# A two-layer decoder: expert results of layer 0 collected inside linear attention, those of layer 1 written straight to the output

## The chip, the cores and the metric

One core of one Trainium2 chip runs the whole program. The metric is the device time of one execution in microseconds (us); lower is better. The engines are TensorE (PE; weight loads PEld), VectorE (DVE), ScalarE (ACT), GpSimd (POOL) and SyncE (SP, which here only issues DMAs).

## What is computed

x has 16 batch rows (NB) of 112 tokens (S) with 256 features (D), all float32; a context of 16 x 375 x 128 is read by both cross attentions. Each sublayer adds to x what it makes of the normalised x:

```python
x = x + line_attention(layernorm(x))          # layer 0, causal
x = x + cross_attention(layernorm(x), ctx)
x = x + moe(layernorm(x))                     # 8 experts, two per token, softmax weights
x = x + linear_attention(layernorm(x))        # layer 1
x = x + cross_attention(layernorm(x), ctx)
x = x + moe(layernorm(x))                     # 8 experts, one per token, weight = softmax probability

def linear_attention(h):
    q, k, v, gate = h @ Wq.T, h @ Wk.T, h @ Wv.T, h @ Wg.T      # 8 heads of 32
    q, k = rope(q), rope(k)
    num = scale * q @ (k.T @ v) + v.sum(axis=tokens)            # per head
    den = scale * q @ k.sum(axis=tokens) + S
    o = num / den + conv5(v) + lepe_b                           # five taps along the tokens, per feature
    return (o * gate) @ Wo.T

def moe(h):                                                     # for every chosen expert e of a token
    return sum(weight[e] * (relu(h @ W1[e] + b1[e]) @ W2[e] + b2[e]) for e in chosen)
```

## The kernel before, in words

x stays in SBUF as 16 blocks of 112 x 256, one for each batch row. The stages follow one another with a barrier and a clearing of semaphores between them (`Phase.close`): line attention, cross attention, route, experts, combine for layer 0, then linear attention, cross attention, route, experts, combine for layer 1. Inside a stage every engine has its own list of instructions, written out by hand in the order in which they run; semaphores join the lists. There is no scheduler.

`route` (L1450) ranks the tokens by expert in one long chain of small VectorE instructions (each waits for the one before, `link`). It makes tiles of 128 places, 35 in layer 0 and 21 in layer 1, with the row of xn that each place reads and the row of ys that it writes. Places without a token get spare rows behind the real ones. It also makes `wt`, the weight of each expert for each token, which TensorE turns and ScalarE copies to `g.wtT`. POOL starts the weights of the first two tiles.

`experts` (from L1650) runs a tile at a time. POOL gathers 128 rows of the normalised x (1024 B each) and W1 and W2 of the tile's expert (one row of 8224 and one of 8192 B for each partition) two tiles ahead, with four slots. TensorE does 16 matmuls for the hidden layer (L1747) and 8 for y (L1758); ScalarE and VectorE share the relu; VectorE copies y out of PSUM; POOL scatters it to the rows of ys in DRAM (L1702).

`combine` (L1822) loads ys with SP in blocks of four batch rows (L1896, 448 KB a transfer, eight in layer 0, four in layer 1). TensorE makes the weighted biases from `g.wtT` and `g.b2`. In layer 0 ScalarE scales the first expert's rows (L1848), POOL adds them to x, VectorE scales the second's and adds the bias (L1863), adds to x (L1870) and takes the row statistics. In layer 1 there is one expert's row, and SP stores x to the output row by row.

`linear_attention` (L1109) handles one batch row t in each step, spread over four steps. TensorE: q and k (L1166), k times v (L1185), the turn of q, v and gate together (L1174), the turn of the gated o (L1225), the convolution as ten matmuls with diagonal tap matrices (L1207), numerators and denominators in one bank, with a second matmul that adds the sum of v (L1216, L1217), the turn of the next x (L1159), the turn of v (L1199), the out product (L1232). VectorE: denominators and division (L1342 to L1349), addition of the output to x (L1366), rope (L1327, L1330), convolution and gate (L1356, L1362), masking of kv (L1338), the next normalised row (L179), statistics (L1370, L1372). POOL adds the two rope parts (L1405) and a bias row, behind a first block in which it makes row scales for all 16 rows; ScalarE copies from PSUM.

The loop that sets the order of VectorE's list before:

```python
for t in range(NB + 3):
    if on(t - 2): divide(t - 2)
    if on(t - 3): add_out(t - 3)
    if on(t):     rope(t)
    if on(t - 2): add_conv(t - 2); gate_row(t - 2)
    if on(t - 1): mask_kv(t - 1)
    if on(t + 1): normed_row(t + 1)
    if on(t - 3): row_stats(t - 3)
```

## Time and profile before

| what | value |
| --- | --- |
| median of three runs | 1533.31 us (1509.91 to 1537.43) |
| profiled execution | 1531.19 us, span of its core 1529.5 us |
| TensorE busy | 1360.6 us, 89% of the span |
| VectorE busy | 689.8 us, 45% |
| ScalarE busy | 531.4 us, 35% |
| POOL busy | 461.9 us, 30% |
| stages, us from the span's start | line attention to 152, cross attention to 497, route to 523, experts to 786, combine to 820, linear attention to 986, cross attention to 1320, route to 1338, experts to 1499, combine to 1529.5 |

The trace gives for each instruction its start and duration on its engine, in us from the start of the span. A window view adds up busy time in a stretch; a timeline lists instructions in order of time, runs of the same one drawn together, with the idle time before them and what ended it in square brackets. L1166 is line 1166 of the kernel before.

### The profile page before, as it was taken

The page shows a single profiled execution, that of the slowest core. Times are in us where ns is not written, and L with a number is a line of the kernel's source. Part 1 is how long each engine was busy: PE and PEld are TensorE (multiplying, and loading weights), DVE is VectorE, ACT ScalarE, POOL GpSimd, SP SyncE. Part 2 cuts the span into 40 slices and gives each one's busy share as a digit, 9 for nine tenths or more (in the row PEclk, how much of TensorE's full clock was granted, in tenths as well). Part 3 has the DMA queues.
Part 4 walks back from the last instruction along what each step waited for, and adds up shares of the span by engine and source line. Part 5 has one row for each costly group of instructions (what it writes and reads, how often), then busy time and mean ns, then how long its engine had stood idle before and what let it go on. Part 6 is the DMA issues. An engine that isn't in the chain of part 4 may idle for free. (4 is left out here: it accounts for less than half of the span.)

```text
span 1529.5 us, 34716 instructions
## 1 busy us (share of the span) xinstructions
PE 1360.6 (89%) x13764; PEld 1063.5 (70%) x13764; DVE 689.8 (45%) x1661; ACT 531.4 (35%) x1158; POOL 461.9 (30%) x631
## 2 busy tenths in 40 slices
PE   5997999999998399999975999799999999589995
PEld 3665467777777399999963666556777776489993
DVE  4774345555551622222226555535555553412223
ACT  2785145555552122222211222115555554212220
POOL 5993300100000256665634222300000000156640
PEclk9998599999996599999986999869999999789996
DMA  6000011111110488999850000011111110368983
GB/s 232 2 2 1 22 29 40 37 40 37 35 30 10 174 283 324 328 323 328 325 164 13 1 1 1 7 23 35 35 35 38 40 40 17 120 246 316 325 296 103
DMA packets 60627, 170.56 MB, mean 112 GB/s; under 512 B 18523, under 2 KB 41675, under 8 KB 46028
## 3 DMA queue, kind: packets, MB, share of 16 engines
q0 software_dynamic: 21504, 132.36, 24.2%
q1 hardware_dynamic: 38988, 36.30, 9.1%
q8 instruction: 97, 1.59, 0.4%
q14 instruction: 38, 0.31, 0.1%
HBM read 139.37 MB, written 12.85 MB: 100 GB/s over the span
## 5 line engine op out<-in xcount | busy, mean ns | idle before, releaser
L985 DVE TENSOR_REDUCE xa_mx<-xa_ps_s 112x2 f32<-112x750 f32 x256 | 240.9, 941 | 242.1 <-PE xa_ps_s L696 238.6
L902 ACT ACTIVATE xa_p<-xa_ps_p 125x672 f32<-125x672 f32 x256 | 187.2, 731 | 232.3 <-PE xa_ps_p L702 232.3
L702 PEld LDWEIGHTS xa_ps_p<-xa_qT,xa_kT 32*125 32x125 f32 x3072 | 195.4, 187 | 92.6 <-ACT xa_p L902 62.9
L702 PE MATMUL xa_ps_p<-xa_qT,xa_kT 32*125 32x112 f32 x3072 | 238.8, 287 | 21.9 <-DVE xa_mx L985 10.4
L696 PE MATMUL xa_ps_s<-xa_kT,xa_qT 32*112 32x375 f32 x1024 | 239.1, 544 | 3.1 <-DVE xa_mx L985 3.1
L1747 PEld LDWEIGHTS ex_ps_h<-ex_xT,ew_w 128*128 128x128 f32 x1792 | 212.4, 195 | 4.8 <-issue 2.0
L1747 PE MATMUL ex_ps_h<-ex_xT,ew_w 128*128 128x128 f32 x1792 | 212.9, 278 | 1.3 <-ACT ex_xT L1777 1.3
L1758 PE MATMUL ex_ps_y<-ew_w,ex_hT 128*128 128x256 f32 x896 | 202.7, 379 | 0.0
L1758 PEld LDWEIGHTS ex_ps_y<-ew_w,ex_hT 128*128 128x128 f32 x896 | 165.9, 190 | 20.2
L1781 ACT ACTIVATE ex_hT<-ex_ps_h,ew_w 128x128 f32<-128x128 f32 x224 | 70.1, 364 | 281.2 <-PE ex_ps_h L1747 281.2
L1793 DVE TENSOR_SCALAR ex_hT<-ex_ps_h,ew_w 128x128 f32<-128x128 f32 x224 | 68.2, 346 | 158.1 <-PE ex_ps_h L1747 158.1
L1100 POOL TENSOR_SCALAR rstd<-mv 112x1 f32<-112x1 f32 x32 | 7.1, 222 | 423.1 <-DVE mv L1025 423.1
L1801 DVE COPY ex_y<-ex_ps_y 128x256 f32<-128x256 f32 x56 | 23.8, 425 | 173.3 <-PE ex_ps_y L1758 173.3
L742 PE MATMUL xa_ps_o<-xa_p,xa_v 125*17 125x112 f32 x3072 | 101.3, 266 | 0.0
L573 POOL TENSOR_TENSOR line_inv<-line_ss,nhalf 112x32 f32<-112x32 f32 x16 | 87.6, 5477 | 9.4 <-DVE line_ss L478 9.3
L696 PEld LDWEIGHTS xa_ps_s<-xa_kT,xa_qT 32*112 32x112 f32 x1024 | 73.0, 177 | 13.5 <-issue 6.9
L742 PEld LDWEIGHTS xa_ps_o<-xa_p,xa_v 125*17 125x17 f32 x3072 | 67.7, 99 | 14.4 <-issue 0.9
L774 PE MATMUL xa_ps_k<-cT,wk_x 128*128 128x375 f32 x128 | 61.7, 566 | 15.2 <-DVE lg L1048 10.9
L1105 POOL TENSOR_TENSOR x<-x,crow 112x256 f32<-112x256 f32 x16 | 11.6, 726 | 190.1 <-DVE xa_xn L179 190.1
L1686 POOL DMA_INDIRECT ex_xg<-xn,ex_now x56 | 55.8, 996 | 22.9 <-issue 21.1
L1702 POOL DMA_INDIRECT ys<-ex_y,ex_to x56 | 56.6, 1011 | 9.0 <-issue 7.7
L913 ACT ACTIVATE xa_kU<-xa_ps_k,bk_x 128x375 f32<-128x375 f32 x64 | 36.7, 574 | 47.9 <-PE xa_ps_k L774 47.8
(306 smaller groups left out, 2007.2 us busy)
## 6 DMA issues: line engine op xcount, KB each, us to landing
xa_kT<-xa_kU SPq DMA_DIRECT2D x128, 93.8 KB, 2.2
cb_yg<-ys SPq DMA_DIRECT2D x12, 448.0 KB, 8.1
xa_qT<-xa_qU SPq DMA_DIRECT2D x64, 56.0 KB
xn<-xa_x SPq DMA_DIRECT2D x32, 112.0 KB, 2.1
cT<-in_ctxT SPq DMA_DIRECT2D x4, 750.0 KB, 8.3
xa_qT<-xa_nmT SPq DMA_DIRECT2D x128, 1.8 KB
x<-in_x SPq DMA_DIRECT2D x4, 448.0 KB, 5.5
out_x<-x SPq DMA_DIRECT2D x16, 112.0 KB
```

The source lines that it names most:

```text
L573: pool.tensor_tensor(inv[:, b % 2], ss[:, b % 2], g.nhalf[:, :], ALU.pow).then_inc(inv_done, 1)
L696: return pe.matmul(bsc[0:S, i, 0:CL], qT[r:r + 32, b % RB, n, :], kT[r:r + 32, b % RB, n, :], start=True, stop=True)
L702: return pe.matmul(bp[0:CT, i, c * S:(c + 1) * S], kT[r:r + 32, b % RB, n, c * CT:(c + 1) * CT], qT[r:r + 32, b % RB, n, :], start=True, s ...
L742: last = pe.matmul(bo[32 * j:32 * j + HD + 1, n * S:(n + 1) * S], vb[:, b % VB, c, 4 * n + j, :], p[slot % 4][:, j % 2, c * S:(c + 1) * S] ...
L774: pe.matmul(bk[:, 0:CL], g.wk_x[:, layer, m * P:(m + 1) * P], g.cT[:, b, :], start=True, stop=True).then_inc(k_made, 1)
L902: act.activation(p[slot % 4][:, :, :], bp[0:CT, :, 0:NC3 * S], ACT.Exp).then_inc(exped, 1)
L985: dve.tensor_reduce(mx[:, b % 2, j:j + 2, n], bsc[0:S, :, 0:CL], AX, ALU.max).then_inc(maxed, 1)
L1702: pool.indirect_dma_start(y_dram, bass.IndirectOffsetOnAxis(ap=to[:, slot, :], axis=0), y[:, slot % 2, :], None) \
L1747: last = pe.matmul(bh[k][:, (j % 2) * SLOTS:(j % 2 + 1) * SLOTS], w[:, u, (1 - c) * FF + j * P:(1 - c) * FF + (j + 1) * P], xT[:, 1 - c, : ...
L1758: last = pe.matmul(by[u % 2][:, 0:D], hT[:, u % 2, j, :], w[:, u, 2 * FF + FJ + j * D:2 * FF + FJ + (j + 1) * D], start=(j == 0), stop=(j ...
L1781: last = act.activation(hT[:, u % 2, 2 * k + i, :], bh[k][:, i * SLOTS:(i + 1) * SLOTS], ACT.Relu, bias=bias(u, 2 * k + i))
L1793: last = dve.tensor_scalar(hT[:, u % 2, 2 * k + i, :], bh[k][:, i * SLOTS:(i + 1) * SLOTS], bias(u, 2 * k + i), 0.0, ALU.add, ALU.max)
```

## The change

*Combine.* It goes in both layers, and with it `g.b2`, `g.wtT`, the matrix `wt` of the routes with its 16 turns, and the load of b2. The second bias, repeated for 128 partitions, stands behind W2 in DRAM (rows of 9216 instead of 8192 B), and is loaded with it.

*Layer 0.* VectorE adds the bias row while it takes y out of PSUM (`tensor_tensor` in place of `tensor_copy`). Linear attention loads ys in pairs of rows (16 DMAs of 224 KB) and collects row by row inside its loop: ScalarE scales the first expert's row (`weigh`), POOL adds it to x (`base`), VectorE adds the second's and takes statistics (`collect`), POOL makes the row's scale and shift (`row_scale`), ScalarE normalises (`normed_row`).

*Linear attention, turned.* v and gate are made with features on the partitions (eight matmuls of 112 columns); v is made a second time with tokens on the partitions (two of 256) for k times v. The five taps run on turned v: the middle one with its bias on ScalarE (`vT_copy`), the other four on VectorE (`side_taps`). Numerators come out turned, the denominators in a small product of their own; VectorE inverts them, ScalarE widens them to 32 columns a head, TensorE turns that (`inverse_spread`), VectorE multiplies (`divide`). The gated o is turned already. VectorE, not POOL, adds the rope parts.

*Layer 1.* The rows in DRAM that the experts gather become 513 floats: normalised x, x, and the gate weight. The second cross attention stores x there with a second DMA a row; the route stores the 1792 weights with one DMA of single floats. VectorE prepares y as bias times weight plus x (`base_rows`) and adds the weighed PSUM (`add_rows`); POOL scatters that to the output itself, with rows beyond the last token dropped.

```diff
@@ linear_attention(nc, g) -> linear_attention(nc, g, y_dram): TensorE
-            def convolution(b):
-                pe.wait_ge(vT_copied, b + 1)
-                reused(pe, conv_added, b)
-                for m in range(2):
-                    for n in range(TAPS):
-                        last = pe.matmul(bc[0:S, m * P:(m + 1) * P], vT[:, m, n:n + S], taps[:, m, n, :],
-                                         start=(n == 0), stop=(n == TAPS - 1))
...
+            def turned_values_gates(b):
+                reused(pe, conv_based, b)
+                reused(pe, g_copied, b)
+                for r in range(2):
+                    for m in range(2):
+                        for c in range(2):
+                            last = pe.matmul(bvg[:, (2 * r + m) * S:(2 * r + m + 1) * S], g.w_l1[:, c, 2 + r, m * P:(m + 1) * P],
+                                             xT[:, c, :], start=(c == 0), stop=(c == 1))
...
             def out_product(b):
-                pe.wait_ge(o_t, b + 1)
+                pe.wait_ge(gated, b + 1)
...
@@ the same, ScalarE
+            def weigh(b):
+                if b % 2 == 0:
+                    act.wait_ge(y_in[b // 2], 32)
+                act.activation(yg[:, b, 0, :], yg[:, b, 0, :], ACT.Copy, scale=g.wtop[:, 0, b:b + 1]).then_inc(scaled, 1)
...
+            for b in range(3):
+                weigh(b)
+            normed_row(0)
+            weigh(3)
+            normed_row(1)
             x_copy(0)
             for t in range(NB + 2):
+                if on(t - 2):
+                    num_copy(t - 2)
+                    widen(t - 2)
                 if on(t - 1):
+                    sums_copy(t - 1)
                     q_copy(t - 1)
                 if on(t):
                     v_copy(t)
+                    vT_copy(t)
                     g_copy(t)
...
                 if on(t + 1):
                     x_copy(t + 1)
+                if on(t + 2):
+                    normed_row(t + 2)
+                if on(t + 4):
+                    weigh(t + 4)
@@ the same, VectorE
+            def side_taps(b):
+                dve.wait_ge(vT_copied, b + 1)
+                dve.wait_ge(conv_based, b + 1)
+                for i, n in enumerate(SIDE):
...
+                    for m in range(2):
+                        dve.scalar_tensor_tensor(conv[:, b % 2, m, lo:hi], vT[:, b % 2, m, lo + d:hi + d], g.lepe[:, m, n:n + 1],
+                                                 conv[:, b % 2, m, lo:hi], ALU.mult, ALU.add).then_inc(conv_sum, 1)
...
+            def collect(b):
+                if b % 2 == 0:
+                    dve.wait_ge(y_in[b // 2], 32)
+                dve.wait_ge(x_based, b + 1)
+                dve.scalar_tensor_tensor(g.x[:, b, :], yg[:, b, 1, :], g.wtop[:, 1, b:b + 1], g.x[:, b, :],
+                                         ALU.mult, ALU.add).then_inc(y_summed, 1)
...
@@ the same, GpSimd and SyncE
+            def base(b):
+                pool.wait_ge(scaled, b + 1)
+                pool.tensor_tensor(g.x[:, b, :], g.x[:, b, :], yg[:, b, 0, :], ALU.add).then_inc(x_based, 1)
+
+            def row_scale(b):
+                pool.wait_ge(y_stats, 2 * b + 2)
...
+            for b in range(3, NB):
+                base(b)
+                row_scale(b - 1)
...
+            for n in range(LOADS):
+                for k in range(2):
+                    rows = y_dram[(1 + k * NB + 2 * n) * S:(3 + k * NB + 2 * n) * S]
+                    sp.dma_start(yg[:, 2 * n:2 * n + 2, k, :], rows.rearrange("(b t) d -> t b d", t=S)).then_inc(y_in[n], 16)
@@ cross_attention, SyncE
-                sp.dma_start(xn_dram[b * S:(b + 1) * S, :], x2[:, b % 4, :]).then_inc(x2_stored[b % 4], 16)
+                sp.dma_start(xn_dram[b * S:(b + 1) * S, 0:D], x2[:, b % 4, :]).then_inc(x2_stored[b % 4], 16)
+                if layer == 1:
+                    sp.dma_start(xn_dram[b * S:(b + 1) * S, D:2 * D], g.x[:, b, :]).then_inc(x_stored, 16)
@@ route
-            pe.wait_ge(weighed, 1)
-            for b in range(NB):
-                last = pe.transpose(bw[b // 4][0:NE, (b % 4) * S:(b % 4 + 1) * S], wt[:, b, :], g.ident[0:S, 0:S])
...
+        if layer == 1:
+            @block.sync
+            def _(sp):
+                sp.wait_ge(weighed, 1)
+                sp.dma_start(xn_dram[:, 2 * D:2 * D + 1].rearrange("(b t) o -> t b o", b=NB),
+                             g.wtop[:, 0, :].unsqueeze(2), allow_slow_non_contiguous=True).then_inc(stored, 16)
+                sp.wait_ge(stored, 16)
@@ experts
-    xg = ph.sb("xg", [P, NW, D])
+    xg = ph.sb("xg", [P, NW, D + layer * (D + 1)])
...
+                    reused(pool, y_copied, m - 1)
                     gather(m + 2, (u + 2) % NW)
...
+            def base_rows(m, u, loads):
+                dve.wait_ge(x_in[u], 16 * loads)
+                dve.wait_ge(w2_in[u], 16 * loads)
+                dve.scalar_tensor_tensor(y[:, u % 2, :], w[:, u, W2_ROW:W_ROW], xg[:, u, 2 * D:2 * D + 1], xg[:, u, D:2 * D],
+                                         ALU.mult, ALU.add).then_inc(y_based, 1)
+
+            def add_rows(m, u):
+                dve.wait_ge(y_made, m + 1)
+                dve.wait_ge(y_based, m + 1)
+                dve.scalar_tensor_tensor(y[:, u % 2, :], by[u % 2][:, 0:D], xg[:, u, 2 * D:2 * D + 1], y[:, u % 2, :],
+                                         ALU.mult, ALU.add).then_inc(y_copied, 1)
@@ decoder
-            combine(nc, g, layer, top, y_dram[layer], out if layer == 1 else None)
@@ layout
-        out[f"experts{l}b"] = w2
+        b2 = np.repeat(a[f"L{l}_ffn_b2"], P, axis=0)
+        out[f"experts{l}b"] = np.concatenate([w2, b2], axis=1)
```

This is VectorE's list in linear attention, one step in the steady part of before (`lin_ps_c` is the convolution's bank, `lin_ps_nd` that of numerators and denominators, `lin_og` the gated row):

```order
L1342 TENSOR_SCALAR lin_inv<-lin_ps_nd 112x8
L1344 TENSOR_TENSOR lin_inv<-lin_inv,lin_ps_nd 112x8
L1346 RECIPROCAL lin_inv<-lin_inv 112x8
L1349 TENSOR_TENSOR lin_o<-lin_ps_nd,lin_inv 112x256
L1366 TENSOR_TENSOR x<-x,lin_ps_o 112x256
L1327 TENSOR_TENSOR lin_t<-lin_ps_qk,rope 112x512
L1330 TENSOR_TENSOR lin_t<-lin_ps_qk,rope 112x16x16 x2
L1356 TENSOR_TENSOR lin_o<-lin_o,lin_ps_c 112x256
L1362 TENSOR_TENSOR lin_og<-lin_o,lin_gate 112x256
L1338 TENSOR_TENSOR lin_kv<-lin_ps_kv,lin_mask 128x272
L179 TENSOR_SCALAR lin_xn<-x,mv,rstd 112x256
L1370 BN_STATS lin_stats<-x 112x6
```

Of these the copy out of the convolution's bank, the division by a widened inverse in one instruction and the normalising (L179) go from VectorE or change their form.

The same step of the change begins with the inverse, the collecting of row t+3, the addition of the output and the rope (`lin_yg` are the loaded expert results, `lin_den` the denominators):

```order
L1395 TENSOR_SCALAR lin_den<-lin_ps_kv 112x8
L1399 RECIPROCAL lin_inv<-lin_den 112x8
L1429 SCALAR_TENSOR_TENSOR x<-lin_yg,wtop,x 112x256
L1432 BN_STATS lin_first_stats<-x 112x6
L1434 BN_AGGR mv<-lin_first_stats 112x2
L1417 TENSOR_TENSOR x<-x,lin_ps_o 112x256
L1362 TENSOR_TENSOR lin_t<-lin_ps_qk,rope 112x512
L1365 TENSOR_TENSOR lin_t<-lin_ps_qk,rope 112x16x16 x2
L1369 TENSOR_TENSOR lin_qk<-lin_t 112x512
```

The collecting and the rope sum (L1369) have come to VectorE, and the rope now stands behind the inverse and the collecting.

The step's second part on VectorE has the masks, the division, convolution and gate, the taps and the statistics (`lin_numv` are the numerators with the sum of v, `lin_conv` the convolution's sum):

```order
L1376 TENSOR_TENSOR lin_kd<-lin_ps_kv,lin_heads 128x8
L1378 TENSOR_TENSOR lin_kv<-lin_ps_kv,lin_mask 128x256
L1404 TENSOR_TENSOR lin_o<-lin_numv,lin_ps_nd 128x224
L1409 TENSOR_TENSOR lin_o<-lin_o,lin_conv 128x224
L1413 TENSOR_TENSOR lin_oT<-lin_o,lin_gate 128x224
L1390 SCALAR_TENSOR_TENSOR lin_conv<-lin_vT,lepe,lin_conv 128x110 x2
L1390 SCALAR_TENSOR_TENSOR lin_conv<-lin_vT,lepe,lin_conv 128x111 x4
L1390 SCALAR_TENSOR_TENSOR lin_conv<-lin_vT,lepe,lin_conv 128x110 x2
L1421 BN_STATS lin_stats<-x 112x6
```

The eight tap instructions of 110 and 111 columns are new, and stand behind the gate of the row before; the division stands behind the masks instead of at the step's start.

This is TensorE's list in linear attention, one step of before, in which the numerators' pair L1216 and L1217 stands twice (`lin_ps_vg` is the bank of v and gate, `lin_ps_a` that of the turned x and o):

```order
L1166 MATMUL lin_ps_qk<-w_l,lin_xT 112x512 x2
L1185 MATMUL lin_ps_kv<-lin_v,lin_qk 128x136 x2
L1192 MATMUL lin_ps_t<-ident,lin_qk 128x112 x2
L1174 MATMUL lin_ps_vg<-w_l,lin_xT 112x512 x2
L1225 MATMUL lin_ps_a<-ident,lin_og 128x112 x2
L1207 MATMUL lin_ps_c<-lin_taps,lin_vT 112x128 x10
L1216 MATMUL lin_ps_nd<-lin_kv,lin_qT 112x136
L1217 MATMUL lin_ps_nd<-lin_v,ones 112x128
...
L1159 MATMUL lin_ps_a<-ident,lin_xn 128x112 x2
L1199 MATMUL lin_ps_t<-ident,lin_v 128x112 x2
L1232 MATMUL lin_ps_o<-wo_l,lin_oT 112x256 x2
```

Ten tap matmuls, the turns of v and o and the products of ones with v stand here and nowhere in the change.

TensorE's step of the change is this (`lin_wide` are the widened inverses, `lin_kd` the masked key sums):

```order
L1182 MATMUL lin_ps_qk<-w_l,lin_xT 112x512 x2
L1238 MATMUL lin_ps_nd<-ident,lin_wide 128x112 x2
L1211 MATMUL lin_ps_kv<-lin_v,lin_qk 128x129 x2
L1214 MATMUL lin_ps_kv<-ones,lin_v 128x1 x2
L1221 MATMUL lin_ps_t<-ident,lin_qk 128x112 x2
L1189 MATMUL lin_ps_v<-w_l,lin_xT 112x256 x2
L1198 MATMUL lin_ps_vg<-lin_xT,w_l 128x112 x8
L1175 MATMUL lin_ps_a<-ident,lin_xn 128x112 x2
L1246 MATMUL lin_ps_o<-wo_l,lin_oT 112x256 x2
L1229 MATMUL lin_ps_kv<-lin_kd,lin_qT 112x4 x2
L1231 MATMUL lin_ps_nd<-lin_qT,lin_kv 128x112 x2
```

The turned inverse has come to stand behind the query-key product and eight matmuls make v and gate turned; the out product, which waited for ScalarE's copy of the turned o, stands ahead of the numerators and waits for VectorE's gate.

## Rows read from the trace of the kernel before

**Rows 1.** windows: length, busy (count) per engine, TensorE clock, DMA share, GB/s
```profile
0.00:152.00 152.00, 127.36 (x1478) 84.03 (x1478) 97.54 (x327) 92.76 (x178) 106.48 (x51) 0.95 0.18 60
...
1320.00:1338.00 18.00, 4.84 (x36) 3.41 (x36) 13.80 (x56) 2.12 (x5) 4.45 (x7) 0.59 0.64 234
...
828.00:970.00 142.00, 131.66 (x757) 92.98 (x756) 80.21 (x201) 29.98 (x91) 30.54 (x30) 1.00 0.00 1
...
560.00:748.00 188.00, 188.00 (x1299) 177.26 (x1299) 42.70 (x130) 42.44 (x130) 114.32 (x182) 1.00 0.90 323
...
1368.00:1469.00 101.00, 101.00 (x698) 95.22 (x697) 22.60 (x70) 22.89 (x70) 61.41 (x97) 1.00 0.91 326
```

**Rows 2.** timeline 782 to 832: start, us, engine, line, operation, output<-input, shapes, [idle]
```profile
784.22 0.99 POOL L1702 DMA_INDIRECT ys<-ex_y,ex_to  x1
790.86 6.17 SPq L1896 DMA_DIRECT2D cb_yg<-ys  x8
...
796.28 1.71 ACT L1848 ACTIVATE cb_yg<-cb_yg,wtop 112x256 f32<-112x256 f32 x4 [16.61 <-DMA cb_yg<-ys]
...
802.42 0.83 DVE L1870 TENSOR_TENSOR x<-x,cb_yg 112x256 f32<-112x256 f32 x1
...
824.06 3.75 PE L1166 MATMUL lin_ps_qk<-w_l,lin_xT 128*112 128x512 f32 x4 [0.45 <-ACT lin_xT L1267]
```

**Rows 3.** timeline 895 to 916, one row of linear attention
```profile
895.59 0.17 DVE L1342 TENSOR_SCALAR lin_inv<-lin_ps_nd 112x8 f32<-112x8 f32 x1 [2.37 <-PE lin_ps_nd L1217]
...
895.79 0.16 DVE L1344 TENSOR_TENSOR lin_inv<-lin_inv,lin_ps_nd 112x8 f32<-112x8 f32 x1
...
896.67 1.88 PE L1166 MATMUL lin_ps_qk<-w_l,lin_xT 128*112 128x512 f32 x4
...
898.59 0.69 DVE L1327 TENSOR_TENSOR lin_t<-lin_ps_qk,rope 112x512 f32<-112x512 f32 x1 [1.29 <-PE lin_ps_qk L1166]
...
899.20 0.74 DVE L1330 TENSOR_TENSOR lin_t<-lin_ps_qk,rope 112x256 f32<-112x256 f32 x2
...
900.02 1.27 POOL L1405 TENSOR_TENSOR lin_qk<-lin_t 112x512 f32<-112x512 f32 x1 [2.57 <-DVE lin_t L1330]
900.31 1.26 DVE L1362 TENSOR_TENSOR lin_og<-lin_o,lin_gate 112x256 f32<-112x256 f32 x1
...
901.87 2.35 PE L1207 MATMUL lin_ps_c<-lin_taps,lin_vT 128*112 128x128 f32 x20
...
905.16 0.17 DVE L1342 TENSOR_SCALAR lin_inv<-lin_ps_nd 112x8 f32<-112x8 f32 x1 [2.37 <-PE lin_ps_nd L1217]
```

**Rows 4.** timeline 966 to 987, end of linear attention
```profile
985.23 0.18 DVE L1372 BATCH_NORM_AGGREGATE mv<-lin_stats 112x2 f32<-112x6 f32 x1
```

**Rows 5.** timeline 70 to 80, line attention, VectorE beside POOL
```profile
68.53 5.50 POOL L573 TENSOR_TENSOR line_inv<-line_ss,nhalf 112x32 f32<-112x32 f32 x1 [0.90 <-DVE line_ss L478]
...
73.54 0.25 DVE L469 TENSOR_TENSOR line_m<-line_pts 112x96 f32<-112x96 f32 x1
...
74.00 0.78 POOL L570 TENSOR_TENSOR x<-x,crow 112x256 f32<-112x256 f32 x1
...
74.22 0.77 DVE L473 TENSOR_TENSOR line_sq<-line_line 112x192 f32<-112x192 f32 x1
```

**Rows 6.** timeline 496.5 to 546, route of layer 0
```profile
499.87 0.29 DVE L1567 SCALAR_TENSOR_TENSOR rt_lg<-rt_oh,lg 112x128 f32<-112x128 f32 x1
```

**Rows 7.** timeline 1310 to 1356, last row of the second cross attention
```profile
1311.49 0.57 POOL L1102 TENSOR_TENSOR rstd<-rstd,nhalf 112x1 f32<-112x1 f32 x1
```

**Rows 8.** timeline 1490 to 1530, border after layer 1
```profile
1498.46 0.99 POOL L1702 DMA_INDIRECT ys<-ex_y,ex_to  x1
1508.48 1.92 SPq L1896 DMA_DIRECT2D cb_yg<-ys  x4
...
1525.25 0.75 DVE L1870 TENSOR_TENSOR x<-x,cb_yg 112x256 f32<-112x256 f32 x2
```

**Rows 9.** page part 3, DMA queue: packets, MB, share of 16 engines
```profile
q1 hardware_dynamic: 38988, 36.30, 9.1%
```

More of the change, by code:

```diff
@@ L1113, in linear_attention @@
     HM = MH // 2
-    VW = P + 2 * HM
+    VW = P + 2
+    SIDE = [n for n in range(TAPS) if n != PAD]
+    LOADS = NB // 2
+    yg = ph.sb("yg", [S, NB, 2, D])
+    first_stats = ph.sb("first_stats", [S, 2, 6])
     xn = ph.sb("xn", [S, 2, D])
@@ L1233, in out_product @@
                 last.then_inc(out_made, 1)
-            pe.wait_ge(taps_set, 2 * (TAPS + 1))
-            for m in range(2):
-                last = pe.matmul(bo[0:S, m * P:(m + 1) * P], g.ones[:, 0:S], taps[:, m, TAPS, :], start=True, stop=True)
-            last.then_inc(lift_made, 1)
             x_turn(0)
@@ L1291, in o_copy, with num_copy @@
-            def o_copy(b):
-                act.wait_ge(o_turned, b + 1)
-                reused(act, out_made, b)
-                act.activation(flat(oT[:, :, :]), ba[:, 2 * S:4 * S], ACT.Copy).then_inc(o_t, 1)
+                act.activation(flat(gate[:, b % 3]), bvg[:, 2 * S:4 * S], ACT.Copy).then_inc(g_copied, 1)
+            def num_copy(b):
+                act.wait_ge(num_made, b + 1)
+                reused(act, divided, b)
+                for m in range(2):
+                    last = act.activation(numv[:, m, :], bnd[:, m * S:(m + 1) * S], ACT.Identity, bias=sums[:, b % 2, m:m + 1])
+                last.then_inc(num_copied, 1)
```

435 lines of the change are left out of this document (190 added, 245 removed).

## The prediction, made before the changed kernel ran

> **What bounds the kernel now.** I read the page first (its slices show where TensorE and the DMA engines work), then the windows cut at the stage borders, then the timeline at each border that the change touches, last the timeline of one row inside linear attention.
>
> The windows [rows 1] show three kinds of stage. In both expert stages TensorE is busy all the time (188.00 of 188 us from 560, 101.00 of 101 from 1368, granted clock 1.00), with the DMA engines at 0.90 and 0.91 beside it. In the loop of linear attention TensorE is busy 131.66 of 142 us at clock 1.00, VectorE 80.21: TensorE bounds it. At a border like the layer-1 route (1320 to 1338) TensorE does 4.84 us in 18, at clock 0.59: there a chain of small steps is the time.
>
> The combine of layer 0 is such a border [rows 2]. Its first load is issued at 790.86, ScalarE scales the first row at 796.28, 5.4 us later, VectorE then goes through 16 rows, and linear attention's first query-key matmul starts at 824.06: 33.2 us between, TensorE all but idle. The border after layer 1 [rows 8] is the same: the last scatter is issued at 1498.46, the loads of the combine at 1508.48, the last addition ends at 1526.0, the span at 1529.5. So 21.0 us of the span follow the start of the second combine.
>
> One row of linear attention lasts 9.57 us, 895.59 to 905.16 [rows 3]. The loop from 824.06 to the last statistics at 985.41 [rows 4] is 161.35 us, that is 15 x 9.57 and 17.8 for filling and draining.
>
> **The change, part by part.**
>
> *Border of layer 0.* The combine goes; linear attention loads pairs of rows (224 KB a transfer instead of 448) and collects row by row. The first matmul then waits for this chain: the first pair (between 2.7, half of 5.4, and 5.4; I take 3.9, since part of it is a latency), scaling a row 0.5 (four took 1.71) [rows 2], POOL's base addition 0.75 (0.78 for the same form) [rows 5], then on VectorE a scalar-tensor-tensor behind POOL's second base addition (0.83, as the blocked addition) [rows 2], statistics 0.42 and 0.2: 1.5. POOL's row scale: 0.57 for the power of one column [rows 7] and three more small ones of about 0.2, with gaps 1.5. ScalarE's list has the second normalised row ahead of the first copy of xT, so POOL's third base addition (0.75) and second row scale (1.5) stand in the chain too. Normalising 0.45, copy and turn 0.6. Sum 11.4 us against 33.2: 21.8 saved. What is late next is no longer a load: pairs come every 1.6 us at that rate, a row takes five times as long.
>
> *The loop.* TensorE loses the ten tap matmuls (10 x 128 columns, 2.35 us a row) [rows 3] and the products of ones with v, and turns v and o no more. In columns of full matmuls a row had 4640 (1024 qk, 1024 v and gate, 1280 taps, 272 kv, 528 numerators, 512 out) and gets 3426 (1024 qk, 512 v, 896 turned v and gate, 258 kv, 224 numerators, 512 out). At 1.84 ns a column (1.88 us for 1024) [rows 3] that is 8.5 and 6.3 us. Six transposes and four matmuls with 1 or 4 columns add 1.0, bounded by 0.5 and 1.6: TensorE 7.3 us a row.
>
> VectorE takes over the taps (eight instructions of 112 columns), the rope sum and the collecting. Durations: 0.25 for 96 columns [rows 5] and 0.69 for 512 [rows 3] give 0.15 us and 1.06 ns a column, so 0.42 for 256; the scalar-tensor-tensor of 128 columns took 0.29 [rows 6], the small ones 0.17. A row: inverse 0.37, collect 0.43 + 0.42 + 0.18, addition of the output 0.42, rope 0.69 + 2 x 0.42 and its sum 0.69, masks 0.17 + 0.42, division, convolution and gate 3 x 0.39, taps 8 x 0.28, statistics 0.42 + 0.18. Sum 8.6 us. An instruction that depends on nothing just before starts 0.08 early (512 columns last 0.69, the next starts after 0.61), one that depends starts 0.03 late (0.17, next after 0.20) [rows 3]: 15 x 0.08 off, 10 x 0.03 on: 7.7 us. So VectorE becomes the bound, with TensorE 0.4 behind. In VectorE's order the rope waits for a matmul made a step ahead, the division for a turned inverse whose chain (inverse, widening on ScalarE, turn) has 3 us of other VectorE work beside it; on TensorE the out product waits for the gate, at about 5.5 of 7.7, with 1.5 us of work behind it. I find no wait that closes a longer circle, and take 8.0 for what is left over. 15 x (9.57 - 8.0) = 23.6 saved; the bounds are TensorE's 7.3 (34 saved) and no gain at all.
>
> *POOL's lock.* The gate's product took 1.26 us beside POOL's 1.27 [rows 3], and the squares (both inputs in SBUF) ended 0.21 us after POOL's 0.78 [rows 5]; under POOL's 5.50 us power, an instruction with both inputs in SBUF took 0.25. Thus the wide addition blocks them, the small ones hardly. The new loop has 13 such instructions a row, and one wide addition of 0.75 on POOL. ScalarE releases it last in its step, which by the sums above falls on statistics and inverse, which are not held. I take 0.1 of the 0.3 over 7.7 for it; if it falls on the taps, 0.75 x 15 = 11 us. The Trainium skill (SBUF — State Buffer, Who interferes with whom) says that a VectorE instruction with two SBUF inputs and a GpSimd one that reads SBUF exclude each other for a whole instruction. Read for every POOL instruction it would add POOL's 1.9 us to VectorE's row, which is the first rival; the 5.50 us power in the rows speaks against that reading.
>
> *Border of layer 1.* The combine goes. The last scatter's closing stays (10.0 us to the next block) [rows 8], and what follows it to the program's end, which before follows the output's stores, lies between 0 and the 3.5 us from the last addition (1526.0) to 1529.5; I take 0.8, as no store is waited for. The span ends near 1509.3 instead of 1529.5: 20.2 saved. Bounds: 17 if the scatter into the output lands later, 24 if the 10.0 shrinks to the 6.6 of the first layer.
>
> *Routes.* Three VectorE instructions of the 0.29 kind go in layer 0, partly under the count: 0.6 saved. In layer 1 one goes and one comes; new is the store of 1792 single gate values. A packet of that kind of queue took 57 ns on average (9.1% of 1529.5 us x 16 engines over 38988 packets) [rows 9], so 112 an engine are 6.4 us alone; it starts about 3 us into an 18 us stage [rows 1], so it is hidden unless the weight loads hold it. Between 0 and +8, I take +2. The Trainium skill (DMA: Bandwidth & Descriptors, Specifications) says transfers under 512 B cost a read, a change and a write; if that doubles each packet, an estimate by this page is 12.8 us for the store, and the same sum plus about 1 us; no run here shows it yet.
>
> *Experts.* The bias row lengthens W2's rows from 8 to 9 KB, and layer 1 gathers 2052 B a token instead of 1024. A tile moves 2.36 MB before (W1 128 x 8224 B, W2 128 x 8192 B, the rows in and out 128 x 1024 B each), which at 326 GB/s is 7.25 us, its time on TensorE. At a share of 1.0 the engines would move 359 GB/s (323 / 0.90, 326 / 0.91). With the bias row, 0.13 MB, layer 0's tile needs 6.95 us of that: still under TensorE. Layer 1's tile gets the wider gather too, another 0.13 MB, and drops the spare rows of y, on average a third of them (2688 places for 1792 tokens), 0.04 MB: 2.58 MB, 7.2 us, as long as TensorE. Layer 0 takes 0 (to +3), layer 1 +2 (0 to +10). VectorE's second instruction a tile lies ahead of y's end, beside TensorE; without that cover it would cost 0.45 x 21 = 9 us. Sixteen more row stores on SP in the second cross attention lie beside a bound TensorE; the last ends at its border: +0.4.
>
> **Sum**: -21.8 - 23.6 - 20.2 - 0.6 + 2 + 2 + 0.4 = -61.8. The profiled execution took 1531.2 us (span 1529.5), so 1469.4; I say 1469. The median of the runs shown, 1533.31, lies 2.1 above that execution.
>
> **Rivals.**
> 1. VectorE's row is held by POOL (1.9 us: addition 0.75, power 0.57, three of 0.2) or by a wait, and lasts 9.6: the loop gains nothing: 1469 + 15 x 1.6 = 1493. For it: 13 instructions of the blocked form. Against: the power that blocked nothing.
> 2. The experts of layer 1 turn DMA-bound. If a 2052 B row costs twice what its bytes do (128 rows at 359 GB/s are 0.73 us), a tile lasts 7.9 us, 0.7 more, over 20 tiles 14; with the gate store held behind the weights' 2 MB a further 6: 1489. For it: shares of 0.90 and 0.91 before anything is added. Against: W1's rows of 8224 B, no power of two either, are in that share, beside a TensorE that never waits.
> 3. TensorE falls to the low clock in the loop, because it now waits for VectorE: 7.3 us a row become 14.6, so 15 x 6.6 = 99 us more, 1568, slower than before. It decides from about 12.2 us a row. For it: clock 0.59 where it worked 4.84 of 18 us. Against: 0.95 where it worked 127.36 of 152 [rows 1], and the new loop keeps it at 7.3 of 8.0.
>
> **How the numbers follow.** Forecast 0.65 (1454 to 1481), rival 1 0.16, rival 2 0.16, rival 3 0.03. The range goes from TensorE's bound (1458, less 6 for half of the first pair's load and part of the last scatter's closing) to rival 1 with half of rival 2: 1452 to 1502. A change of 2% (what a measurement of this kernel can tell from none) is 31 us. Forecast and rival 2 are faster by more; rival 1 is, too, at 1493, with a third of it over 1501. So faster 0.91, same 0.05, slower 0.04.
>
> **What would show it.** Right: first query-key matmul 11 to 12 us after the first load of ys; 8.0 us a row there, VectorE without gaps; TensorE at clock 1.00; expert tiles of 7.25 us in both layers; the span's end 11 us after the last scatter's issue. Wrong: rows of 9 us with taps of over 0.5 us; tiles longer in layer 1 than in layer 0; the layer-1 route over 18 us with the gate's store last.

## The result, and the profile after

Ten runs of the changed kernel have a median of 1477.43 us (1454.97 to 1498.67), ten of the kernel before 1534.68. Taken over the fast runs alone, those within 1.5% of each kernel's fastest, the ratio is 0.9621. Its 95% interval is 0.9539 to 0.9702, all of it beyond 2%, though the verdict that stands on record beside it is "unclear". The forecast was 1469 with a range of 1452 to 1502. The profiled execution took 1475.97 us, its span is 1474.3.

Cut at the same marks, the two spans differ like this (us; the sum's term as predicted in the last column):

| stretch | before | after | difference | predicted |
| --- | --- | --- | --- | --- |
| first cross attention (unchanged code) | 345.4 | 328.8 | -16.6 | 0 |
| route of layer 0, to the first gather | 25.9 | 25.3 | -0.6 | -0.6 |
| experts of layer 0, first tile to last scatter | 256.2 | 256.2 | 0 | 0 |
| first load of ys to first query-key matmul | 33.2 | 11.6 | -21.6 | -21.8 |
| from there to the last statistics | 161.35 | 142.75 | -18.6 | -23.6 |
| second cross attention | 334.6 | 349.3 | +14.7 | +0.4 |
| route of layer 1, to the first gather | 18.5 | 24.5 | +6.1 | +2 |
| first gather to first tile | 4.15 | 4.74 | +0.6 | 0 |
| experts of layer 1, first tile to last scatter | 154.9 | 156.1 | +1.2 | +2 |
| last scatter's issue to the end | 31.0 | 10.1 | -20.9 | -20.2 |

Without the cross attentions the changed stages give -53.8, where -62.2 had been forecast for them. The two cross attentions happen to cancel (-1.9 together). They are no effect of the change that these runs can show: in the 14 profiles of this study (before, after, twelve experiments) the first one, whose code is the same in all, lasts between 328.6 and 356.4 us. The windows show that the granted clock goes with it, at the start and in the tail of the stage. The first 100 us ran at 0.81 in before and at 0.93 in after. The tails of both cross attentions in before:

```profile
452.00:497.00 45.00, 39.95 (x370) 31.93 (x361) 6.57 (x22) 12.40 (x23) 2.37 (x6) 0.67 0.04 11
...
1286.00:1320.00 34.00, 28.73 (x337) 22.81 (x334) 5.89 (x20) 10.79 (x19) 2.34 (x6) 0.85 0.05 15
```

and in after:

```profile
453.00:481.00 28.00, 22.21 (x292) 17.89 (x291) 5.91 (x20) 9.17 (x16) 2.37 (x6) 0.99 0.06 17
...
1230.00:1278.00 48.00, 42.27 (x346) 33.71 (x346) 5.89 (x20) 11.19 (x21) 2.33 (x6) 0.59 0.07 21
```

The first stage's tail ran at 0.67 in before and at 0.99 in after, the second's at 0.85 and at 0.59. What lowers the clock there isn't shown. So a single pair of executions of this program is compared stage by stage, and only the stages whose clock agrees.

The border of layer 0 [rows 2] now, in the timeline:

```profile
774.05 8.09 SPq L1499 DMA_DIRECT2D lin_yg<-ys  x16
...
777.76 0.91 ACT L1273 ACTIVATE lin_yg<-lin_yg,wtop 112x256 f32<-112x256 f32 x2 [14.92 <-DMA lin_yg<-ys]
...
785.65 3.76 PE L1182 MATMUL lin_ps_qk<-w_l,lin_xT 128*112 128x512 f32 x4 [1.90 <-ACT lin_xT L1284]
```

The first load is issued at 774.05, the first scaling starts 3.7 us later (3.9 was taken), the first query-key matmul at 785.65, 11.6 after the load (11.4).

One row of linear attention [rows 3] in the timeline of after, from one division to the next:

```profile
844.24 0.41 PE L1238 MATMUL lin_ps_nd<-ident,lin_wide 112*128 112x112 f32 x2
...
847.45 0.38 DVE L1404 TENSOR_TENSOR lin_o<-lin_numv,lin_ps_nd 128x224 f32<-128x224 f32 x1
...
848.29 0.39 DVE L1413 TENSOR_TENSOR lin_oT<-lin_o,lin_gate 128x224 f32<-128x224 f32 x1
...
848.60 2.41 DVE L1390 SCALAR_TENSOR_TENSOR lin_conv<-lin_vT,lepe,lin_conv 128x110 f32<-128x110 f32 x8
...
848.74 1.12 PE L1246 MATMUL lin_ps_o<-wo_l,lin_oT 128*112 128x256 f32 x4 [0.15 <-DVE lin_oT L1413]
...
850.53 1.88 PE L1182 MATMUL lin_ps_qk<-w_l,lin_xT 128*112 128x512 f32 x4
...
850.88 0.73 POOL L1462 TENSOR_TENSOR x<-x,lin_yg 112x256 f32<-112x256 f32 x1 [5.71 <-ACT lin_yg L1273]
850.93 0.42 DVE L1421 BATCH_NORM_STATS2 lin_stats<-x 112x6 f32<-112x256 f32 x1
...
855.50 0.38 DVE L1404 TENSOR_TENSOR lin_o<-lin_numv,lin_ps_nd 128x224 f32<-128x224 f32 x1
```

The division at 847.45 comes again at 855.50: 8.05 us a row (8.04 to 8.20 in ten steady rows, 8.09 on average). The eight taps take 2.41 together, POOL's base addition (850.88) lies beside the statistics, and the statistics start 0.08 before the last tap ends: VectorE has no gap. TensorE hardly has one either, as the second of these windows shows (busy 78.99 of 80 us, clock 1.00):

```profile
540.00:730.00 190.00, 190.00 (x1309) 179.06 (x1309) 42.72 (x130) 42.41 (x130) 114.29 (x183) 1.00 0.95 339
820.00:900.00 80.00, 78.99 (x501) 61.94 (x500) 76.28 (x247) 41.65 (x128) 18.54 (x47) 1.00 0.01 1
1278.00:1303.00 25.00, 1.94 (x20) 1.52 (x20) 13.79 (x56) 0.31 (x1) 5.03 (x12) 0.50 0.75 179
1288.00:1296.00 8.00, 0.74 (x16) 0.62 (x16) 6.18 (x22) 0.00 (x0) 0.74 (x1) 0.50 1.10 107
1330.00:1430.00 100.00, 100.00 (x693) 94.32 (x692) 30.01 (x82) 22.30 (x69) 60.20 (x97) 1.00 0.97 356
```

The expert stages [rows 1] keep TensorE busy all the time at DMA shares of 0.95 and 0.97 (0.96 and 0.99 would follow from the forecast's 6.95 and 7.2 us). The route of layer 1 is the surprise: in its middle the DMA engines show as busy (1.10; a packet counts whole in the window where it starts, so a share can pass 1), and move 107 GB/s. Its timeline, and then SP's waits:

```profile
1282.02 0.32 SPq L1588 DMA_DIRECT2D xn<-wtop  x1
...
1287.80 0.94 POOL L1597 DMA_INDIRECT ew_w<-in_experts1b,ew_rows  x1 [0.30 <-issue]
...
1302.37 0.18 POOL L1762 COPY ex_to<-trow 128x1 int32<-128x1 int32 x1 [13.63 <-SPq L1741]
...
1303.29 0.98 POOL L1752 DMA_INDIRECT ex_xg<-xn,ex_now  x1
```

```profile
SPq L1560 <- DMA xn<-wtop: 13.9, 1, 13.9
```

The store of the gates (1282.02) is waited for 13.9 us, the second tile's weights (W2's issued at 1287.80) land at 1301.3, and POOL's first instruction of the experts starts 1.1 us behind that. The same 1.1 us lie between the two events in the kernel before (1337.4 and 1338.5) and in runs 1 and 7, so the route's end waits for these weights.

The end [rows 8] in the timeline; the span ends 10.1 us after this issue:

```profile
1464.15 0.98 POOL L1769 DMA_INDIRECT out_x<-ex_y,ex_to  x1 [0.56 <-issue]
```

### The profile page after: what moved, and what is told of

Same layout as the page of the kernel before. It is cut to its first block and busy times, and to the rows that moved or that the text cites. A ratio compares the mean times of both kernels' runs of the same rounds, so it can differ in the third digit from the quotient of the medians.

```text
span 1474.3 us, 34723 instructions
## 1 busy us (share of the span) xinstructions
PE 1303.0 (88%) x13632; PEld 1037.9 (70%) x13632; DVE 702.1 (48%) x1744; ACT 556.9 (38%) x1246; POOL 444.3 (30%) x654
## 5 line engine op out<-in xcount | busy, mean ns | idle before, releaser
L704 PEld LDWEIGHTS xa_ps_p<-xa_qT,xa_kT 32*125 32x125 f32 x3072 | 198.4, 190 | 95.9 <-ACT xa_p L904 62.0
L704 PE MATMUL xa_ps_p<-xa_qT,xa_kT 32*125 32x112 f32 x3072 | 242.3, 290 | 25.1 <-DVE xa_mx L987 10.0
L698 PE MATMUL xa_ps_s<-xa_kT,xa_qT 32*112 32x375 f32 x1024 | 235.5, 537 | 4.4 <-DVE xa_mx L987 4.3
L1826 PEld LDWEIGHTS ex_ps_y<-ew_w,ex_hT 128*128 128x128 f32 x896 | 165.9, 190 | 20.2
L1880 DVE TENSOR_TENSOR ex_y<-ex_ps_y,ew_w 128x256 f32<-128x256 f32 x35 | 14.9, 424 | 109.3 <-PE ex_ps_y L1826 89.7
L1107 POOL TENSOR_TENSOR x<-x,crow 112x256 f32<-112x256 f32 x16 | 11.6, 727 | 181.4 <-DVE xa_xn L178 181.4
L1845 ACT ACTIVATE ex_xT<-ex_ps_t 128x256 f32<-128x256 f32 x56 | 21.5, 383 | 81.0 <-PE ex_ps_t L1803 81.0
```

What stands on the lines that cost most here:

```text
L698: return pe.matmul(bsc[0:S, i, 0:CL], qT[r:r + 32, b % RB, n, :], kT[r:r + 32, b % RB, n, :], start=True, stop=True)
L704: return pe.matmul(bp[0:CT, i, c * S:(c + 1) * S], kT[r:r + 32, b % RB, n, c * CT:(c + 1) * CT], qT[r:r + 32, b % RB, n, :], start=True, s ...
L1826: last = pe.matmul(by[u % 2][:, 0:D], hT[:, u % 2, j, :], w[:, u, 2 * FF + FJ + j * D:2 * FF + FJ + (j + 1) * D], start=(j == 0), stop=(j ...
```

## The experiments

Each is the changed kernel with one edit; numbers come from one profile each unless said otherwise. "A row" is the time from one division (L1404) to the next in the steady part.

**1. The single-float store away from the route** (`e1_store_early`).

```diff
 route:            - sp.dma_start(xn_dram[:, 2 * D:2 * D + 1]..., g.wtop[:, 0, :]...)
 linear_attention: + the same DMA behind the 16 loads of ys
```

> The store of 1792 single floats is taken out of the layer-1 route and made in linear attention instead, behind the loads of ys, from the weights that layer 0 left there (so layer 1's gate weights are those of layer 0). Theory: the single floats slow the weights of the second tile, and the route's end waits for these weights; without the store in the route they land about 7.5 us after their issue, as before the change, and the time from the route's start to the first gather goes from 24.5 back to 18.5 us. Rival: W2's longer rows (9216 B) hold the weights; then it stays above 22 us. Linear attention keeps its 8.1 us a row under both.

Measured: the first gather 19.13 us after the route's start, W2 of the second tile landed 8.06 us after its issue. The windows of this run over the same weights, the second one over the last 7 us:

```profile
1286.00:1292.00 6.00, 0.00 (x0) 0.00 (x0) 5.38 (x22) 0.00 (x0) 2.07 (x3) 0.50 0.97 352
1292.00:1299.00 7.00, 0.74 (x16) 0.62 (x16) 5.33 (x21) 0.00 (x0) 0.00 (x0) 0.50 0.75 305
```

305 GB/s where the changed kernel had 107. So the store held the weights, not the longer rows: against the 18.46 of before 0.7 us are left, 0.55 of them in W2's landing (8.06 for 7.51). In linear attention, where nothing else waits for the store, SP's wait for it is:

```profile
SPq L1168 <- DMA xn<-wtop: 10.9, 1, 10.9
```

That is not the store's own time, as the loads of ys stand ahead of it in the same queue. The last of them landed 17.6 us after the first was issued (16.3 in the changed kernel), the store 2.2 us later.

**2. The same number of writes, 512 B each** (`e2_wide_store`).

```diff
-  xn1 rows of 2 * D + 1 floats;  store g.wtop[:, 0, :].unsqueeze(2)
+  xn1 rows of 2 * D + 128 floats; ScalarE spreads wtop to gw [S, NB, 128]; store gw
```

> The route stores each gate weight 128 times, 512 B a token instead of 4 (rows in DRAM of 2560 instead of 2052 B, a ScalarE copy of 2048 columns ahead of the store). If it is the short writes that cost (a read, a change and a write of a larger piece each), 0.9 MB at 359 GB/s is 2.6 us beside the weights, and the first gather comes 19 to 21.5 us after the route's start. If it is the number of descriptors (1792 in both), it stays at 24 us or more.

Measured: the first gather 21.0 us after the route's start, with 379 GB/s where the single floats gave 107:

```profile
1296.00:1305.00 9.00, 0.74 (x16) 0.62 (x16) 6.23 (x22) 0.00 (x0) 0.78 (x1) 0.50 0.99 379
```

128 times the bytes in as many pieces cost 3.5 us less. The store itself was waited for as long (13.5 us, 13.9 in the changed kernel); it is the weights beside it that get through. So the short write is dear, and the number of pieces is not. The pitch of the rows changed with the length (2560 for 2052 B), and no run parts the two. The direction is that of the rule that the prediction had weighed (the Trainium skill, DMA: Bandwidth & Descriptors, Specifications: under 512 B a read, a change and a write); the trace shows the 107 GB/s, not the three steps. The prediction's estimate from that page, 12.8 us for the store, is not borne out by run 1, where its packets begin some 13 us after the first load's issue and it landed at 19.8; beside the weights it was waited for 13.9.

**3. No taps on VectorE** (`e3_no_taps`; the convolution keeps its middle tap alone).

```diff
                 if on(t - 1):
-                    side_taps(t - 1)
```

> VectorE's eight tap instructions a row are left out (the convolution keeps its middle tap alone). Theory: VectorE's list is what bounds a row, with TensorE close behind: without the 2.4 us of taps a row lasts what TensorE needs, 7.0 to 7.4 us instead of 8.1. Rival: a circle of waits (gate, out product, numerators, inverse, turned inverse, division, gate) sets the row; then it stays at 7.8 or more.

Measured: 8.0 us a row (7.92 to 8.06). My theory of the row fell: VectorE's list is not what keeps it from 7.4. VectorE's waits over some ten rows:

```profile
DVE lin_den L1395 <- PE lin_ps_nd L1231: 15.5, 10, 2.0
DVE x L1430 <- POOL x L1461: 6.5, 10, 1.8
```

It waits 1.55 us a row for the numerators and 0.65 for POOL's base addition, which waits for ScalarE's scaling, the last entry in its step.

**4. Tap waits by halves** (`e4_tap_waits`).

```diff
-                    if i:
-                        dve.wait_ge(conv_sum, 8 * b + 2 * i)
                     for m in range(2):
+                        if i:
+                            dve.wait_ge(conv_sum, 8 * b + 2 * i - 1 + m)
```

> Each tap waits only for the tap before it of its own half, not for both halves. In the profile the second tap of a pair starts 0.25 us after the first, the next pair 0.36 later. Theory (VectorE's list bounds the row): three gaps of 0.11 us go, and a row lasts 7.75 to 7.85 us instead of 8.1. Rival (a circle through TensorE and ScalarE bounds it): 8.1 as before.

Measured: rows of 7.8 to 8.15, 7.95 on average, and 140.1 us instead of 142.75 for the whole loop. Between the two theories: VectorE's list counts, but something stands right behind it.

**5 and 6. Half of the turned matmuls away, with and without taps** (`e5_half_gate`, `e6_no_taps_half_gate`; the gate is then the turned v).

```diff
-                for r in range(2):
+                for r in range(1):
                     for m in range(2):
                         for c in range(2):
                             last = pe.matmul(bvg[...], g.w_l1[...], xT[:, c, :], ...)
```

> Four of the eight matmuls that make v and gate turned are left out (the gate is then the turned v); the taps stay. They take 0.88 us of TensorE's row. After the run without taps (8.0 us a row where 7.0 to 7.4 was expected, TensorE without gaps) the theory is: VectorE and TensorE each need nearly the whole row, about 8.0 and 7.8 us, so that taking from one alone gives nothing. Then a row lasts 7.9 to 8.1 us here. Rival: TensorE alone is the bound; then 7.2 to 7.4.

> Both cuts: no taps on VectorE, and the gate's four matmuls left out. Theory (two engines of nearly equal need): a row lasts 7.1 to 7.3 us, though each cut alone gave nothing or almost nothing. Rival (a circle of waits, from numerators over inverse, rope, masks, division and gate back to the numerators): 7.7 or more.

Measured: 8.52 us a row with the taps, 7.92 and 7.99 by turns without. Neither theory had the first: less work made the row longer. Its timeline:

```profile
872.73 2.88 DVE L1390 SCALAR_TENSOR_TENSOR lin_conv<-lin_vT,lepe,lin_conv 128x110 f32<-128x110 f32 x8
...
874.06 0.52 ACT L1273 ACTIVATE lin_yg<-lin_yg,wtop 112x256 f32<-112x256 f32 x1
...
874.66 0.82 POOL L1462 TENSOR_TENSOR x<-x,lin_yg 112x256 f32<-112x256 f32 x1 [6.00 <-ACT lin_yg L1273]
```

ScalarE comes earlier now, so POOL's base addition starts at 874.66, while the taps run, and the taps take 2.88 instead of 2.41. The view of that tile has the tap that was held:

```profile
L1390 DVE SCALAR_TENSOR_TENSOR lin_conv<-lin_vT,lepe,lin_conv x8: 325/332/798, 872.7 to 874.8; 128x110 f32<-128x110 f32 x4, 128x111 f32<-128x111 f32 x4
```

One tap of 0.80 where the others take 0.33. That is POOL's lock of the prediction, 0.47 us for the tap, where the forecast had priced it at up to 0.75. In run 6 both engines have gaps, and a row still takes 7.95 on average; TensorE waits for the gate and VectorE for the numerators in its timeline:

```profile
869.58 0.17 DVE L1395 TENSOR_SCALAR lin_den<-lin_ps_kv 112x8 f32<-112x8 f32 x1 [1.50 <-PE lin_ps_nd L1231]
...
875.58 1.12 PE L1246 MATMUL lin_ps_o<-wo_l,lin_oT 128*112 128x256 f32 x4 [1.11 <-DVE lin_oT L1414]
```

So the theory of two engines of nearly equal need, made after run 3, fell too, and its rival, a circle of waits, stands.

**7. Gates gathered** (`e7_gate_gather`).

```diff
 route:   + pe.transpose(bw[0:NB, 0:S], g.wtop[:, 0, :], ...); ScalarE copy to gT; sp.dma_start(gate_dram as [NB, S], gT)
 experts: + pool.indirect_dma_start(gg[:, slot, :], None, gate_dram, ...)      # beside the gather of xg, now 2048 B a row
```

> The gate weights are turned on TensorE and stored as 16 rows of 448 B in a place of their own; the experts gather them with one more indirect DMA a tile (128 single floats), and the rows of xn are 2048 B. Theory: without the single-float store the first gather comes 19.1 to 19.8 us after the route's start instead of 24.5. The tiles stay at 7.25 us if single floats that are read cost as little time on the DMA engines as their packets show when written (10 ns each); if each costs 60 ns as a packet of 1024 B does, 8 an engine are 0.5 us a tile, the share goes from 0.97 over 1, and a tile lasts 7.5 or more.

Measured: 19.08 us, tiles of 7.24 to 7.25:

```profile
1350.00:1430.00 80.00, 80.00 (x555) 75.51 (x554) 24.05 (x66) 18.10 (x56) 60.04 (x89) 1.00 0.97 359
```

Gathering 128 single floats a tile left the share at 0.97. Reading single floats is cheap here, writing them is not. The end got longer, though: 11.86 us from the last scatter's issue, as in runs 11 and 12, where the changed kernel has 10.1. What these 1.75 us are isn't shown.

**8. The layer-1 half alone** (`e9_old_linear`).

```diff
-            linear_attention(nc, g, y_dram[0])            # new
+            combine(nc, g, 0, 2, y_dram[0], None)         # behind the experts of layer 0, without the bias products
+            linear_attention(nc, g)                       # of before
```

> The layer-1 half of the change alone: the combine of layer 0 (without its bias, which the experts add as in the change) and the linear attention of before stand in place of the new linear attention. Theory (the halves are independent): from the first load of ys to the first query-key matmul 32 to 33.5 us, from there to the last statistics 161 us, the layer-1 stages as in the changed kernel, the end 10.2 us after the last scatter's issue. Rival: the shorter border shifts time into the next stages; then the cross attention after it starts more than 1.5 us late or the loop differs from before.

Measured: 33.7 us from the first load to the first query-key matmul, 161.26 from there to the last statistics, the second cross attention 0.9 us behind these, 24.6 in the route, 156.0 in the experts, and 10.1 at the end. The two halves are independent; the row-by-row half is worth 22.1 + 18.5, the output half 20.9 less the 7.9 of the route and the experts' start and tiles.

**9. All rows collected ahead of the loop** (`e10_collect_first`).

```diff
-            for b in range(3): collect(b)
+            for b in range(NB): collect(b)
...
-                if on(t + 3): collect(t + 3)
```

> All 16 rows of expert results are collected ahead of the loop, none inside it. In the changed kernel the first product waits for three rows. Theory: a collected row ahead of the loop costs the longest of its engines, POOL with base and row scale (2.1 us a row in the profile's start), so 13 more rows put the first query-key matmul 20 to 28 us later (32 to 40 us after the first load), and the loop wins at most 13 x 0.5 = 7 us: its rows fall from 8.1 to the 7.4 to 7.7 of the last rows, which collect nothing. Rival: the loads of ys set the pace of the border; then all rows are collected 19 to 21 us after the first load.

Measured: the first query-key matmul 17.9 us after the first load, not 32 to 40. It needs two collected rows, and stands behind ScalarE's 16 scalings, which follow the loads (the last pair is scaled 15.4 us after the first load). What waits longer is VectorE's rope, behind all 16 rows in its list, 41.0 us after the first load where the changed kernel has 15.4. POOL sets the pace, as the theory had it: VectorE waits for its base additions 22.1 us in all, and a pair of rows takes 4.8 us (792.06 is the first load):

```profile
825.47 0.43 DVE L1429 BATCH_NORM_STATS2 lin_first_stats<-x 112x6 f32<-112x256 f32 x1
...
830.26 0.43 DVE L1429 BATCH_NORM_STATS2 lin_first_stats<-x 112x6 f32<-112x256 f32 x1
...
833.04 0.66 DVE L1359 TENSOR_TENSOR lin_t<-lin_ps_qk,rope 112x512 f32<-112x512 f32 x1
```

The loop's rows took 7.53, so of 25.6 lost ahead the loop gave back 5.2. Collecting inside the loop hides most of it: that is worth 20.4 us of what the change gained.

**10. No taps, and the circle shortened** (`e11_no_taps_no_circle`).

```diff
                     widen(t - 2)
+                if on(t + 4): weigh(t + 4)          # was last in ScalarE's step
-                out_product(t - 2); numerators(t - 1)
+                numerators(t - 1); out_product(t - 2)
```

> As the run without taps, and the circle of waits shortened: ScalarE scales the next row's expert result right behind the widening instead of last in its step, and TensorE makes the numerators ahead of the out product. Both earlier cuts left 7.9 to 8.0 us a row, with VectorE waiting 1.5 us for the numerators and 0.5 for POOL's base addition, TensorE 1.0 for the gate. Theory: the circle (5.0 from the collecting to the gate, 2.0 over out product and numerators, 0.4 inverse, 0.5 base) set those rows; here it is 1.4 us shorter, and TensorE's own work is left as the bound: 7.5 to 7.9 us a row, TensorE without gaps. Rival: another wait takes its place; then a row stays at 7.9 or more and TensorE has gaps.

Measured: 7.53 us a row, and TensorE without a gap:

```profile
820.00:900.00 80.00, 80.00 (x529) 65.04 (x528) 59.90 (x179) 42.96 (x137) 23.32 (x49) 1.00 0.00 1
```

That is what TensorE's own work needs. The circle was 7.9 to 8.0, VectorE's list 8.05: three limits within half a microsecond, of which runs 3 and 5 each took one away.

**11 and 12. Both gains, and then with the order of run 10** (`e8_gate_gather_tap_waits`, `e12_both_and_order`), five rounds each; run 12 is run 11 with the edit of run 10.

> The two gains together: gates stored as 16 rows and gathered, and taps that wait for their own half alone. From the stages measured before: 5.5 us in the route and 2.7 us in the loop, 8 us or 0.55% under the changed kernel's stages; the first gather 19.1 us after the route's start, rows of 7.9 us. Against the kernel before some 63 us less outside the cross attentions, a ratio of 0.955 to 0.965. Rival: the two don't add, and the loop or the route is as in the changed kernel.

> As the run before, and the two moves that shorten the circle: the scaling of the next row's result right behind the widening, where POOL's base addition falls beside VectorE instructions that read PSUM, and the numerators ahead of the out product. Theory: VectorE's list (7.9 us with the tap waits) is then the only bound beside TensorE's 7.8: rows of 7.8 to 7.9 us, 0 to 2 us less than the run before. Rival: the base addition falls beside VectorE instructions with both inputs in SBUF and holds them, as in the run with half the gate; then 8.2 or more.

Measured: run 11 has a median of 1473.06 us (6 runs, 1453.24 to 1485.89), a ratio to before of 0.9546, interval 0.9475 to 0.9618; the first gather 19.07 us after the route's start, 140.1 us for the loop. Run 12 has a median of 1468.35 (6 runs, 1443.80 to 1482.38) beside 1534.56 for before; no interval was computed for it. Its loop lasts 135.5 us, with rows of 7.69 where 7.8 to 7.9 had been expected; two divisions of it, and POOL's base addition beside neither taps nor gate:

```profile
833.49 0.38 DVE L1404 TENSOR_TENSOR lin_o<-lin_numv,lin_ps_nd 128x224 f32<-128x224 f32 x1
...
834.64 2.04 DVE L1390 SCALAR_TENSOR_TENSOR lin_conv<-lin_vT,lepe,lin_conv 128x110 f32<-128x110 f32 x8
...
838.45 0.73 POOL L1462 TENSOR_TENSOR x<-x,lin_yg 112x256 f32<-112x256 f32 x1 [4.91 <-ACT lin_yg L1273]
...
841.18 0.38 DVE L1404 TENSOR_TENSOR lin_o<-lin_numv,lin_ps_nd 128x224 f32<-128x224 f32 x1
```

and its window, then VectorE's waits in it:

```profile
830.00:900.00 70.00, 70.00 (x458) 55.67 (x457) 67.48 (x227) 37.91 (x117) 20.70 (x44) 1.00 0.01 2
```

```profile
DVE lin_t L1362 <- PE lin_ps_qk L1182: 0.4, 1, 0.4
```

TensorE shows as busy all the time, 70.00 of 70, but so it does in run 10 at 7.53 a row, so its busy time does not tell what bounds this one. VectorE's list does: it waits 0.4 us in nine rows, its taps take 2.04 instead of 2.41, and 8.05 less these 0.37 is 7.68. That is the theory of this run. By stages run 12 is 12.7 us under the changed kernel (7.3 in the loop, 5.4 in the route), less the 1.75 at the end. The medians have that order, but alone they would not tell it: the cross attentions spread too far.

## Why the prediction came out as it did

*Border of layer 0*: right, each term within some 0.2 us (3.7 for the first pair, 11.6 in all), and run 9 shows the reason: only the rows that the first step needs stand ahead.

*The loop*: 5.0 us too much was forecast, and the step that failed is "15 x (9.57 - 8.0)". It takes 15 full rows for granted. The ropes of the kernel before show that its first two steps are short:

```profile
827.85 0.69 DVE L1327 TENSOR_TENSOR lin_t<-lin_ps_qk,rope 112x512 f32<-112x512 f32 x1 [4.15 <-PE lin_ps_qk L1166]
...
833.03 0.69 DVE L1327 TENSOR_TENSOR lin_t<-lin_ps_qk,rope 112x512 f32<-112x512 f32 x1 [3.50 <-PE lin_ps_qk L1166]
...
841.13 0.69 DVE L1327 TENSOR_TENSOR lin_t<-lin_ps_qk,rope 112x512 f32<-112x512 f32 x1 [1.58 <-PE lin_ps_qk L1166]
```

They take 5.2 and 8.1 us, those of after (ropes at 789.45, 797.46, 804.65) 8.0 and 7.2. So two rows lost 1.9, the other 13 won 21.0 (9.57 to 7.96 on average), and the drain lost 0.5. The row itself was forecast at 8.0 and took 8.05, but not for the reasons given: VectorE's list needs 8.05, not 7.7, since a tap takes 0.33 and not 0.28 (the counts of 15 early and 10 late starts fit: 8.93 - 1.23 + 0.35). TensorE needs 7.53 (run 10), not 7.3. And "no wait that closes a longer circle" was wrong: numerators, inverse, base addition, collecting, rope, masks, division, gate and out product close one of 7.9 to 8.0 (runs 3 and 6). Its links are read from the lists and the waits; run 10 cuts two of them at once, and no run times one alone. VectorE's list covered the circle. That the row still came out near 8.0 is luck in part: the list was 0.35 short, and the 0.3 set aside for the lock and for what is left over filled it.

*POOL's lock*: 0.1 was taken, and in the changed kernel the base addition falls where the prediction put it, on statistics and inverse (one tap in the whole loop, of 0.87, met it). Run 5 shows the price elsewhere, 0.47 us for the tap that is held. The Trainium skill (SBUF — State Buffer, Who interferes with whom) has the two exclude each other for a whole instruction; a single tap of 0.80 beside a base addition of 0.82 agrees. POOL's power, which reads SBUF too, does not, and there the measurement decides: in the kernel before, 15 instructions of the first stage with both inputs in SBUF (L469) lasted 0.25 to 0.28 under it and 0.25 without. In the new loop no tap met a small POOL instruction; the collecting, which also has both inputs in SBUF, lasted up to 0.49 beside them, and 0.43 to 0.48 in run 12, where it meets none. So the prediction's argument holds, and the first rival's 1.9 us a row are not there.

*Border of layer 1*: right, 10.1 for 10.8.

*Routes*: -0.6 was right in layer 0. In layer 1 the term of +2 was undersized, 6.1 within its bounds of 0 to 8, and its direction was wrong: "it is hidden unless the weight loads hold it". The store holds the weight loads (run 1), and the route's end waits for these. The mean of 57 ns a packet was no measure of it, nor would the packets' own time be: the engines show as busy and move a third as much.

*Experts*: 0 and +1.2 for 0 and +2; rival 2 did not come, the wider gather went through at 0.97. From the first gather to the first tile layer 1 took 0.6 longer, where the sum had nothing.

*Second cross attention*: +0.4 can't be told from the spread of the stage (330.4 to 350.3 in the changed kernel and its variants); that stays open.

With -53.8 instead of -62.2 in its stages the profiled execution is at 1476, not 1469; that the total is no farther off also rests on the two cross attentions, whose -16.6 and +14.7 happen to cancel. Rival 1's time (the loop gains nothing) and rival 3's (the low clock) did not come; the clock in the loop was 1.00.

## What to carry to other kernels

A loop's gain is counted from its first to its last row as the trace has them, short first steps included, not as rows times a steady row. Where two engines come within a few per cent of a row, cutting one alone shows nothing or even costs; take the circle of waits apart as well, and look where the cut moves an instruction that locks. A TensorE that shows as busy all the time need not be the bound (7.53 and 7.69 us a row, both without a gap): look for the list that never waits. Keep scattered single-float stores away from loads that something waits for: turn the tile and store rows, and gather the singles on the reading side.
